# Layer 0 of a graph network: one or two gathered tiles of a round are fetched by TensorE instead of by GpSimd

## The edit

From round 4 on, the last tile of the groups in slots 0 and 1 (rounds 4 to 18) or slot 0 (rounds 19 to 37) is not gathered. In rounds 1 and 2 ScalarE and VectorE split the layer-0 table into three bf16 parts, in buffers that are idle in this layer. In each round VectorE then marks the edges of the next round's tiles in 10 pieces of about 5 blocks of nodes (49 blocks), TensorE multiplies the marks with the table, and VectorE adds the three parts into `rows`. To free two PSUM banks, several small results share a bank, with one wait more in `middle`. No chunk is normalised before the end of round 4. In the front, most of `iota` is made by ScalarE instead of GpSimd, a row of ones comes by DMA instead of a memset, and four index loads are queued later.

```diff
+BOOKED0 = 2
+FROM0 = 4
+ERA0 = 10
...
+        flat = [attr[:, :, :].rearrange("p s n -> p (s n)").bitcast(BF16),
+                x1[:, NB:NP // P, :].rearrange("p a d -> p (a d)").bitcast(BF16),
+                hot[:, :, :, :].rearrange("p s i e -> p (s i e)")]
...
+        PIECE0 = [NB * c // ERA0 for c in range(ERA0 + 1)]
...
-        p_top, p_topb, p_newp = bank[0][0:WIN, 0:P], bank[1][:, 0:WIN], bank[1][:, P:P + WIN]
+        p_top, p_topb, p_newp = bank[0][0:WIN, 0:P], bank[0][:, P:P + WIN], bank[0][:, P + WIN:P + 2 * WIN]
...
-        p_node, p_node2 = bank[6], bank[7]
+        p_node, p_node2 = bank[6], bank[6]
+        p_got0 = [bank[i][:, 0:3 * D2] for i in (1, 7)]
...
+        def booked_in(e, w):
+            return BOOKED0 if narrow(e, w) else 1
+        def booked0(it, u, w):
+            return in_era(it) and u < booked_in(it, w)
...
+        def era_at(it, u):
+            return it + 2 if u == SLOTS - 1 else it + 1
+        def pieces_at(u):
+            return (0, 1) if u == SLOTS - 1 else (2 * u + 2, 2 * u + 3)
...
+            def load_src0(it):
+                if not first_era(it, SLOTS - 1):
+                    sp.wait_ge(q_src16, it + 2)
+                for k in range(BOOKED0):
+                    sp.dma_start(src_all0[:, k * P:(k + 1) * P],
+                                 src[src_rows(it + 2, k)].rearrange("(p e) -> p e", p=1).broadcast_to([P, P]))\
+                        .then_inc(q_src, 16)
...
-            pool.iota(iota[:, :], pattern=[[1, NP]], base=0, channel_multiplier=0).then_inc(s_const, 1)
+            pool.iota(iota[:, 0:CN], pattern=[[1, CN]], base=0, channel_multiplier=0).then_inc(s_const, 1)
...
-                    for j in range(TILES - (e is e1 and booked(it, u))):
+                    for j in range(TILES - (booked(it, u) if e is e1 else booked0(it, u, ws[0]))):
...
+                if booked0(it, u, w):
+                    act.wait_ge(q_out, it - FROM0 + 1)
                 act.activation(p_src, rows0(u, it)[:, :, D1], ACT.Copy).then_inc(t0.given, 1)
+            def split0(k):
+                if k > 0:
+                    act.wait_ge(h_rest, k)
+                    act.activation(table0_part(k - 1)[:, :, 1, :], table0_left(k - 1), ACT.Copy).then_inc(h_mid, 1)
+                if k < len(TABLE0):
+                    if TABLE0[k][2] is flat[2]:
+                        act.wait_ge(e0.free, 2 * SLOTS + SLOTS)
+                    act.activation(table0_part(k)[:, :, 0, :], table0_rows(k), ACT.Copy).then_inc(h_hi, 1)
...
+            def shorten_src0(it):
+                act.wait_ge(q_src, 16 * BOOKED0 * (it + 3 - FROM0))
+                if not first_era(it, SLOTS - 1):
+                    act.wait_ge(q_hot, (it + 2 - FROM0) * ERA0)
+                act.activation(src16_0, src_all0, ACT.Copy).then_inc(q_src16, 1)
             def weights(g, it, u, ws):
                 w = ws[0]
+                if split_step(it, u) is not None:
+                    split0(split_step(it, u))
+                if u == SLOTS - 1 and in_era(era_at(it, u)):
+                    shorten_src0(it)
...
+            def fetch0(it, u, c, n):
+                pe.wait_ge(q_hot, piece_no(it, u, c) + 1)
+                if c == 0:
+                    if first_era(it, u):
+                        pe.wait_ge(h_tab, len(TABLE0))
+                    else:
+                        pe.wait_ge(q_out, it + 2 - FROM0)
+                for i, a in enumerate(range(PIECE0[c], PIECE0[c + 1])):
+                    for t in range(n):
+                        last = pe.matmul(p_got0[t], hot0[:, c % HOTS, i, t * P:(t + 1) * P], table0_block(a),
+                                         start=a == 0, stop=a == NB - 1)
...
+                last.then_inc(q_done, 1)
...
                 window_sum(p_acc0, onehot[:, u, :], it, u, range(TILES // 2, TILES), w).then_inc(e0.acc, 1)
+                if in_era(era_at(it, u)):
+                    for c in pieces_at(u):
+                        fetch0(it, u, c, fetched_at(it, u, w))
             def middle(c, blocks=MB):
                 pe.wait_ge(m_col, c + 1)
+                pe.wait_ge(m_g, c + 1)
...
+            def split_rest0(k):
+                if k > 0:
+                    v.wait_ge(h_mid, k)
+                    v.tensor_tensor(table0_part(k - 1)[:, :, 2, :], table0_left(k - 1), table0_part(k - 1)[:, :, 1, :],
+                                    ALU.subtract).then_inc(h_tab, 1)
+                if k < len(TABLE0):
+                    v.wait_ge(h_hi, k + 1)
+                    if k > 0:
+                        v.wait_ge(h_tab, k)
+                    v.tensor_tensor(table0_left(k), table0_rows(k), table0_part(k)[:, :, 0, :], ALU.subtract)\
+                        .then_inc(h_rest, 1)
+            def taken0(it, n):
+                v.wait_ge(q_done, (it + 2 - FROM0) * ERA0)
+                for k in range(n):
+                    last = v.tensor_reduce(rows0(k, it + 1)[:, TILES - 1, :], p_got0[k].rearrange("p (k d) -> p d k", k=3),
+                                           AX.X, ALU.add)
+                last.then_inc(q_out, 1)
+            def marks0(it, u, c, n):
+                if c == 0:
+                    v.wait_ge(q_src16, it + 3)
+                if not first_era(it, u) or c >= HOTS:
+                    v.wait_ge(q_done, piece_no(it, u, c) - HOTS + 1)
+                for i, a in enumerate(range(PIECE0[c], PIECE0[c + 1])):
+                    last = v.tensor_scalar(hot0[:, c % HOTS, i, 0:n], src16_0[:, 0:n], key[:, a:a + 1], None,
+                                           ALU.is_equal)
+                last.then_inc(q_hot, 1)
...
                 if g is not LAST:
+                    if split_step(it, u) is not None:
+                        split_rest0(split_step(it, u))
+                    if u == SLOTS - 1 and in_era(it + 1):
+                        taken0(it, booked_in(it + 1, w))
+                    if in_era(era_at(it, u)):
+                        for c in pieces_at(u):
+                            marks0(it, u, c, fetched_at(it, u, w) * P)
```

More of the change, by code:

```diff
@@ L214, in gnn, with shares, table0_part, table0_block @@
         got = node[:, at_got:at_got + BOOKED * D].rearrange("p (u d) -> p u d", d=D)
+        flat = [attr[:, :, :].rearrange("p s n -> p (s n)").bitcast(BF16),
+                x1[:, NB:NP // P, :].rearrange("p a d -> p (a d)").bitcast(BF16),
+                hot[:, :, :, :].rearrange("p s i e -> p (s i e)")]
+        ROOM = SLOTS * TILES * D * 2 // (3 * D2), (NP // P - NB) * 2 // 3
+        HOT_B = NB - sum(ROOM)
+        PART0 = 5
+        assert HOTS * PART0 * BOOKED0 * P + HOT_B * 3 * D2 <= HOTS * PART * HC
+        def shares(a, n, parts):
+            cuts = [a + n * i // parts for i in range(parts + 1)]
+            return list(zip(cuts, cuts[1:]))
+        TABLE0 = [(b, e, flat[0], 0) for b, e in shares(0, ROOM[0], 4)] + \
+            [(ROOM[0], ROOM[0] + ROOM[1], flat[1], ROOM[0])] + \
+            [(b, e, flat[2], sum(ROOM)) for b, e in shares(sum(ROOM), HOT_B, 3)]
+        PIECE0 = [NB * c // ERA0 for c in range(ERA0 + 1)]
+        assert max(b - a for a, b in zip(PIECE0, PIECE0[1:])) <= PART0 and ERA0 == 2 * SLOTS
+        assert all((e - b) * D2 <= RING * CB * D for b, e, _, _ in TABLE0)
+        def table0_part(k):
+            a, b, t, base = TABLE0[k]
+            return t[:, (a - base) * 3 * D2:(b - base) * 3 * D2].rearrange("p (a k d) -> p a k d", k=3, d=D2)
+        def table0_block(a):
+            k = next(k for k, (b, e, _, _) in enumerate(TABLE0) if b <= a < e)
+            return table0_part(k)[:, a - TABLE0[k][0], :, :].rearrange("p k d -> p (k d)")
+        def table0_rows(k):
+            a, b = TABLE0[k][0:2]
+            return x1[:, a:b, :]
+        def table0_left(k):
+            n = TABLE0[k][1] - TABLE0[k][0]
+            return rowu[:, :, :].rearrange("p r e -> p (r e)")[:, 0:n * D2].rearrange("p (a d) -> p a d", d=D2)
+        hot0 = flat[2][:, HOT_B * 3 * D2:HOT_B * 3 * D2 + HOTS * PART0 * BOOKED0 * P]\
+            .rearrange("p (s i e) -> p s i e", s=HOTS, i=PART0)
+        at_src0 = N + WIN
+        assert at_src0 + BOOKED0 * P <= NP
+        src_all0 = node[:, at_src0:at_src0 + BOOKED0 * P].bitcast(INT32)
+        src16_0 = node[:, NP + at_src0:NP + at_src0 + BOOKED0 * P // 2].bitcast(INT16)
         pair = ctx.enter_context(nc.psum_tensor("pair", [P, 2, 512], FP32))
@@ L282, in __init__ @@
                 self.dst = sems(f"e{n}_dst", SLOTS)
-                self.attr = sems(f"e{n}_attr", SLOTS)
+                self.attr = sems(f"e{n}_attr", SLOTS) if n else None
                 self.rows = sems(f"e{n}_rows", SLOTS)
@@ L287, in __init__ @@
                 self.acc = sem(f"e{n}_acc")
-                self.v = sem(f"e{n}_v")
+                self.v = None if n else sem(f"e{n}_v")
         class Top:
@@ L304, in __init__ @@
                 self.w = sem(f"{n}_w")
+        q_src = sem("q_src")
+        q_src16 = sem("q_src16")
+        q_hot = sem("q_hot")
+        q_done = sem("q_done")
```

(151 more changed lines are left out.)

## The program it belongs to

```python
# layer 0
h = x @ W
a_src, a_dst = h @ att_src, h @ att_dst
e = leaky_relu(a_src[src] + a_dst[dst], 0.2)
m = segment_max(e, dst)
e = exp(e - m[dst])
alpha = e / (segment_sum(e, dst)[dst] + 1e-16)
x = layernorm(x + tanh(segment_sum(h[src] * alpha, dst) + bias))   # with self loops added to the edges
# layer 1
h = gelu(x @ W_pre + b_pre)
z = x + segment_sum(h[src] * edge_attr, dst)
y = gelu(gelu(z @ W1 + b1) @ W2 + b2)
x = layernorm(x + z + y)
```

## The kernel as it stood

| | |
|---|---|
| median of 3 runs | 5499.02 us (5495.18 to 5508.21) |
| profiled execution, its own time | 5476.94 us |
| span of its trace | 5475.1 us |
| PE busy | 2709.5 us (49%) |
| VectorE (DVE) busy | 2433.5 us (44%) |
| ScalarE (ACT) busy | 1280.0 us (23%) |
| GpSimd (POOL) busy | 2783.9 us (51%) |
| granted clock of TensorE, 800 to 2737 us (layer 0) | 0.50 |
| granted clock of TensorE, 2900 to 5475 us (layer 1) | 0.80 |

### Its profile

The page is one execution under the profiler, slowest core; times in us unless marked ns, Lnnn a source line. Parts: engine busy times, 40 slices in busy tenths (PEclk is TensorE's granted clock), DMA queues, the critical chain, the costliest instruction groups (busy, mean ns, idle before and its releaser), DMA issues.

```text
span 5475.1 us, 66826 instructions
## 1 busy us (share of the span) xinstructions
PE 2709.5 (49%) x16640; PEld 2054.4 (38%) x16641; DVE 2433.5 (44%) x6241; ACT 1280.0 (23%) x3881; POOL 2783.9 (51%) x2950
## 2 busy tenths in 40 slices
PE   3323323323232332233346666677667767667776
PEld 1322222222222222222234454455554545455554
DVE  4333333333444444444444444445445555445554
ACT  2322223323333333343420000111011111111111
POOL 5455555555555555545544444455444444445543
PEclk6555555555555555555557887787787878778886
DMA  3111111111111111111122222232222222222322
GB/s 71 24 34 31 31 31 32 31 31 31 32 31 32 32 31 30 31 30 32 31 70 60 58 57 54 59 63 64 58 61 61 57 60 63 57 59 62 66 61 47
DMA packets 351566, 254.21 MB, mean 46 GB/s; under 512 B 254112, under 2 KB 279153, under 8 KB 351322
## 3 DMA queue, kind: packets, MB, share of 16 engines
q0 software_dynamic: 94016, 146.16, 13.7%
q1 hardware_dynamic: 242688, 99.68, 8.1%
q10 hardware_dynamic: 14618, 6.14, 0.4%
HBM read 244.43 MB, written 7.25 MB: 46 GB/s over the span
## 4 chain that ended last, share of the span: by engine, by line
another core or an unknown queue 27%; PE 26%; issue 21%; DVE 15%; ACT 6%; DVEq 3%; ACTq 2%; POOL 0%; DMA 0%; SPq 0%; POOLq 0%
PE bank L1072 17%; PE bank L1059 4%; DVE hot L1486 4%; ACT onehot L740 2%; PE bank L987 2%; DVE score L1343 1%; DVEq L1258 1%; DVE score L1326 1%; ACT L782 1%; DVE rows L1512 1%; DVE newp L1334 1%; DVE score L1332 1%; PE bank L983 1%; DVE other L1321 1%
## 5 line engine op out<-in xcount | busy, mean ns | idle before, releaser
L688 POOL DMA_INDIRECT rows<-table,src_i x2850 | 2693.1, 945 | 2605.2 <-DMA src_i<-in_src_dram 1711.9
L1072 PE MATMUL bank<-node,hot 128*128 128x288 bf16 x9310 | 1465.7, 317 | 432.9 <-issue 412.7
L1072 PEld LDWEIGHTS bank<-node,hot 128*128 128x128 bf16 x9310 | 984.5, 108 | 869.2 <-issue 540.0
L1486 DVE TENSOR_SCALAR hot<-node,key 128x642 bf16<-128x642 int16 x1862 | 872.6, 539 | 915.5 <-remote 692.3
L987 PE MATMUL bank<-onehot,rows 128*97 128x72 f32 (+1 forms) x3048 | 584.9, 369 | 1050.5 <-ACT onehot L770 798.3
L987 PEld LDWEIGHTS bank<-onehot,rows 128*97 128x97 f32 x3048 | 530.8, 281 | 1089.9 <-issue 1024.7
L1059 PE MATMUL bank<-onehot,rows 128*96 128x40 f32 (+1 forms) x3128 | 373.5, 272 | 327.0 <-issue 190.9
L1059 PEld LDWEIGHTS bank<-onehot,rows 128*96 128x96 f32 x3128 | 349.5, 187 | 367.7 <-issue 354.9
L892 ACT ACTIVATE pair<-dst_i 128x8 f32<-128x8 int32 x196 | 35.3, 180 | 1929.9 <-DVE rows L1512 1047.1
L740 ACT ACTIVATE onehot<-iota,far_dst 128x72 f32 (+1 forms) x1564 | 384.3, 328 | 23.6 <-ACT far_dst L737 0.7
L983 PE MATMUL bank<-top_diag,ones 40*128 40x40 f32 (+1 forms) x392 | 132.2, 438 | 513.0 <-DVE top_diag L1301 303.9
(11 more groups left out here) (202 smaller groups left out, 2061.2 us busy)
## 6 DMA issues: line engine op xcount, KB each, us to landing
attr<-in_edge_attr_dram SPq DMA_DIRECT2D x190, 336.0 KB
rows<-table,src_i POOLq DMA_INDIRECT x2850
node<-in_src_dram SPq DMA_DIRECT2D x195, 64.0 KB
attr<-in_edge_attr_dram SPq DMA_DIRECT2D x190, 48.0 KB
dst_i<-in_dst_dram SPq DMA_DIRECT2D x200, 4.0 KB
src_i<-in_src_dram SPq DMA_DIRECT2D x195, 4.0 KB
src_i<-in_src_dram SPq DMA_DIRECT2D x190, 3.5 KB
dst_i<-in_dst_dram SPq DMA_DIRECT2D x190, 3.5 KB
```

The lines of the kernel that those rows point to most:

```text
L688: pool.indirect_dma_start(rows[:, u, j * width:(j + 1) * width], None, table, bass.IndirectOffsetOnAxis(ap=src_i[:, u, j:j + 1], axis=0))\
L1072: last = pe.matmul(p_got[t], hot[:, c % HOTS, i, t * P:(t + 1) * P], tab[:, a, :, :].rearrange("p k d -> p (k d)"), start=a == 0, stop=a = ...
L1486: last = v.tensor_scalar(hot[:, c % HOTS, i, :].rearrange("p (r e) -> p r e", r=3), src16[:, :, 0:ROW3], key[:, a:a + 1], None, ALU.is_equal)
```

## Forecast, written ahead of the run

GpSimd's bursts of gathers were taken to set the round in layer 0. Saved gathers 61 us, less 15 for the table split and about 5 for exposed marks, gave some 40 us gain: 5460 us, range 5385 to 5580.

## Measured

Change in run time: +5.5%.

The kernel became slower: 5795.5 us against 5497.1 us, a ratio of 1.0554 (95% interval 1.0522 to 1.0586), 298 us more. The forecast was 5460 us, in a range of 5385 to 5580.

The account below looks back on a forecast made before the run.

Parts of the forecast that it names:

- The idle time that was to take the work up: In layer 0, TensorE, VectorE and ScalarE are each busy under half the time; most added work should fall into idle time.
- What the saved gathers are worth: On GpSimd in layer 0: 49 gathers removed at 1.25 us each, saving 61 us.
- The cost of one piece of work: Layer 0: a matmul 0.25 us, 4.9 or 2.5 us a group on TensorE; marks 2 to 3 us a group on VectorE.
- How much of it is exposed: In layer 0, most added work falls into idle time; about 5 us for exposed marks, no term for matmuls.
- two stages: Layer 0, 800 to 1600 us: narrow groups at 13.6 us; 1600 to 2737 us: wide groups at 14.1 us.
- hides in waits: VectorE in layer 0: work of 5.0 us in a narrow group, 6.4 us in a wide one, hardly moves the pace.
- the stretch that the prediction read: Layer 0: VectorE idle 11.04 us, resuming about 2 us after a burst's last gather; GpSimd awaits the freed slot's indices 4.94 us.
- The rival: Layer 0: marks and fetches in series with the slot-freeing chain, each free 1 us later in 170 groups; 5610 us, slower 0.31.
- The split of the table: Splitting the layer-0 table in rounds 1 and 2 adds perhaps 15 us.

## Afterwards

### Why the prediction was wrong

The main cause of the loss: the added work lengthens the chain that frees the buffer slots, and most of that comes from the fetch matmuls on TensorE, for which the forecast put in nothing. The kernel after takes 1.0554 of the time of the kernel before. With four fifths of its fetch matmuls left out and every mark kept, the ratio was 1.0088; with four fifths of the marks left out and every matmul kept, 1.0354; with four fifths of both left out, 1.0017.

The idle time that was to take the work up did not do so. An engine tells another of finished work by raising a counter, and in layer 0 VectorE stands still at waits for counts of TensorE that rise late while GpSimd issues gathers: for 946 us before and 929 us after. This sum lay between 837 and 946 us in all seven kernels that kept the gathers or left out 50 to 54 of them, and was 0 in a kernel with two gathers a group. Layer 0 became 318 us longer (2284 to 2602 us) and VectorE was busy in it for 319 us longer (909 to 1228 us), but that the two are equal is chance: with all marks and a fifth of the matmuls VectorE was busy for 1209 us and layer 0 took only 2373 us. Putting the other matmuls back made it 229 us longer: VectorE was busy for 20 us of them, the late counts took 91 us more and its other waits 118 us.

- **What the saved gathers are worth: right in the sum, partly by luck.** The prediction put a gather at 1.25 us and the saving at 61 us for 49 gathers (the diff leaves out 50, as rounds 4 to 38 are 35 rounds, 15 narrow and 20 wide). With 54 gathers left out of the kernel before, and nothing in their place, the time fell by 68 us, against 67 us by that price. But the narrow rounds gained 3.4 us each where the price says 2.5, and the wide ones gained nothing where it says 1.25.
- **The cost of one piece of work: about right.** A matmul was put at 0.25 us and the work of a group at 4.9 or 2.5 us on TensorE and 2 to 3 us on VectorE. Twenty matmuls took 4.5 us and ten took 2.7 us (medians); ten marks took 1.7 us while wide and 2.1 us while narrow.
- **How much of it is exposed: wrong, and this step failed.** The prediction read from two stages, 13.6 us a group with 5.0 us of vector work and 14.1 us with 6.4, that more vector work "hides in waits". It carried that over to TensorE's work, gave the marks 5 us and the matmuls nothing. The exposed part comes to some 360 us by an estimate: the loss of 298 us, the saving of 62 us by price and 5 us gained in the front (round 0 starts at 88.6 us instead of 93.5), less 3 us for the split of the table. For vector work alone the reading nearly holds: 228 us more of marks, beside a fifth of the matmuls, cost 39 us. It does not hold for the matmuls. VectorE waits for their counts before it makes the next marks, and these counts are among those that rise late.
- **How that delays the slots** can be seen in one stretch of the trace. The fetch matmuls of a group ended at 2082.81 us, VectorE could make the next marks only at 2086.64 and 2097.14, the second time 2.8 us after a burst of gathers, and then still had 6 us of the next group's chain to do before the slot was free. GpSimd stood for 11.82 us; in the stretch that the prediction read it had stood for 4.94 us. GpSimd's wait for indices over layer 0 grew from 623 to 1018 us, far more than the 62 us saved.
- **Part of the price is one wait inside the change**: the marks wait until TensorE has read an older piece. Without that wait the same work took 5666.0 us, 135 us less by the ratio. The late counts were then met at the transposed maximum of the chain (644 us there), and 3.1% stayed. For the rest the place of the matmuls in TensorE's order is the likely way, as the fetch of a group runs ahead of the next group's window sum; no run moved them to another place, so this is argued and not shown.
- **The rival was named and sized too small.** Marks and fetches "in series with the chain that frees slots" was the stated way to a slower kernel, at 1 us a group and 5610 us, with a chance of 0.31 for slower. The rounds grew by 9.0 us; with the 2.5 or 1.25 us that the saved gathers are worth by price, the change costs 11.5 or 10.3 us a round, 2.1 to 2.3 us a group.
- **The split of the table** was put at 15 us and cost about 3: rounds 1 and 2, in which it runs, took 118.0 us instead of 114.9. Round 3 took 14 us longer (85.7 us instead of 71.7), but there the first marks and fetches run; with a fifth of these it took 56.7 us.

What stays open is why TensorE's counts rise late while gathers are issued. That they do is shown: none did with two gathers a group. Whether the issue of the gathers or their transfers hold them, and whether the matmuls themselves end late or only their counts come late, was not tried.

### What to carry to other kernels

Before you count idle time as room for new work, ask what ends it: a wait that moves along with the work, as here where its end hangs on a burst of gathers that starts only when the same chain has freed a slot, can hide little. Ask it for each engine: here added vector work alone hid for the most part, and added matmuls, whose counts VectorE must wait for, did not. To see which it is, look whether the sum of the waits shrinks in a kernel with the work of one engine put in alone; the saving alone, with nothing in its place, is the other half. And count each new handoff between engines as a place where the chain can be held.

### What the runs showed of the hardware

- While GpSimd issues indirect gathers, in runs of mostly 15 or 16, TensorE's counters rise late. In layer 0 of the kernel before, 144 of the 428 rises that the trace recorded came more than 1.5 us after the instruction's end, the latest 15.9 us after it. None of the recorded rises of the counters of VectorE (1380), ScalarE (612) and GpSimd (85) came more than 0.01 us late. With two gathers a group none of TensorE's 824 did.
- VectorE's waits on these counts are up to 16.4 us long in that trace, and its waits for ScalarE at most 4.1 us. They are met at whichever instruction waits for TensorE: a maximum, an add, a mark. Of its 139 waits for late counts, 65 ended about 2 to 3 us after the last gather of a run; the others ended during a run or soon after it.
- The Trainium skill ("SBUF — State Buffer", section "Who interferes with whom") says that on trn2 a `tensor_reduce` of VectorE never contends with GpSimd for their shared port. The maximum at L1300 of the kernel before is such an instruction and was held for 312.6 us in 43 waits; by that rule the shared port is not what held it. This agrees with the trace, in which the count that it waits for rises late. No run here shows what holds the count.
- TensorE's granted clock rose from 0.50 (the lower level, 1.2 GHz, throughout) to 0.60 in layer 0 (2.4 GHz for 19% of the stretch) when it was busy for 1128 of 2602 us instead of 694 of 2284; with all marks and a fifth of the matmuls it was 0.50, busy for 835 of 2373 us. The higher clock did not make up for the work.
